# Moving the transfer of the last image group's patches ahead of the first group's gate broadcasts

**Profile.** One profiled execution on the slowest core, in us unless ns is written; L12 is line 12 of the kernel. 1 busy time (PEld: TensorE's weight loads), 2 busy tenths in 40 slices (PEclk: granted clock), 3 DMA queues, 4 the chain that ended last, 5 costly groups with the idle time before them and its releaser, 6 DMA issues.

```text
span 254.0 us, 4370 instructions
## 1 busy us (share of the span) xinstructions
PE 241.0 (95%) x1508; PEld 220.9 (87%) x1508; DVE 191.3 (75%) x490; ACT 150.8 (59%) x311; POOL 17.9 (7%) x29
## 2 busy tenths in 40 slices
PE   8789789899999999999999999999999999999994
PEld 6676367677588898999999999999999999999993
DVE  5489988999989999999797799877423275854542
ACT  2698979978769998754776961436531442132220
POOL 6100302003101000101100001010000010000000
PEclk9999999999999999999999999999999999999999
DMA  6957290000000341000005510000254000015410
GB/s 170 321 199 294 86 283 22 0 3 0 0 3 13 100 102 44 0 3 0 1 6 153 177 59 1 1 3 0 73 174 138 25 3 0 1 36 100 100 32 27
DMA packets 13165, 17.46 MB, mean 69 GB/s; under 512 B 2359, under 2 KB 11224, under 8 KB 13016
## 3 DMA queue, kind: packets, MB, share of 16 engines
q1 hardware_dynamic: 12872, 17.08, 22.2%
q10 hardware_dynamic: 272, 0.11, 0.2%
HBM read 16.20 MB, written 0.99 MB: 68 GB/s over the span
## 4 chain that ended last, share of the span: by engine, by line
PE 67%; DVE 5%; SPq 5%; ACT 4%; issue 3%; DMA 2%; DVEq 0%
PE PG L978 17%; PE PA L998 17%; PE PG L980 11%; PE PF L998 6%; SPq L343 5%; PE PQ L978 3%; PE PX L1029 2%; PE PQ L980 2%; PE PG L1149 1%; PE PG L1148 1%; DMA pat<-in_patches 1%; PE PF L1013 1%; PE PF L988 1%; DVE stack L692 1%; PE PX L978 1%
## 5 line engine op out<-in xcount | busy, mean ns | idle before, releaser
L584 ACT ACTIVATE act<-PG,columns 128x222 f32<-128x222 f32 (+3 forms) x56 | 28.4, 507 | 58.5 <-PE PG L980 55.1
L978 PE MATMUL PG<-stack,hi_egu 128*128 128x222 f32 (+1 forms) x288 | 62.2, 324 | 0.0
L927 DVE SCALAR_TENSOR_TENSOR hid<-PG,columns,act 128x222 f32<-128x222 f32 (+1 forms) x52 | 27.2, 524 | 29.5 <-PE PG L980 25.0
L998 PE MATMUL PA<-w_ed,hid 128*124 128x192 f32 (+1 forms) x240 | 46.2, 327 | 0.3 <-DVE hid L936 0.3
L978 PEld LDWEIGHTS PG<-stack,hi_egu 128*128 128x128 f32 x288 | 45.6, 190 | 0.7 <-DVE hid L927 0.2
L980 PE MATMUL PG<-stack,lo_egu 128*128 128x222 f32 (+1 forms) x192 | 42.7, 304 | 0.0
L998 PEld LDWEIGHTS PA<-w_ed,hid 128*124 128x124 f32 (+1 forms) x240 | 38.6, 183 | 0.9 <-DVE hid L936 0.8
L980 PEld LDWEIGHTS PG<-stack,lo_egu 128*128 128x128 f32 x192 | 31.8, 190 | 0.0
L396 POOL TENSOR_TENSOR rstd<-var,minus_half 112x2 f32<-112x2 f32 (+3 forms) x12 | 13.9, 1156 | 187.6 <-DVE var L671 187.6
L998 PE MATMUL PF<-w_down,mix_hid 128*124 128x192 f32 (+1 forms) x120 | 22.8, 326 | 0.0
L936 DVE TENSOR_TENSOR hid<-hid,gates 128x222 f32<-128x222 f32 (+1 forms) x48 | 21.9, 461 | 0.9
(11 more groups left out here) (248 smaller groups left out, 441.9 us busy)
## 6 DMA issues: line engine op xcount, KB each, us to landing
gates<-in_w_egu SPq DMA_DIRECT2D x6, 512.0 KB, 5.1
gates<-c_rows SPq DMA_DIRECT2D x16, 138.8 KB, 2.8
gates<-c_rows SPq DMA_DIRECT2D x16, 92.5 KB, 2.8
gates<-c_rows SPq DMA_DIRECT2D x16, 83.2 KB, 2.6
w_ed<-in_w_ed SPq DMA_DIRECT2D x1, 1152.0 KB, 7.5
gates<-c_rows SPq DMA_DIRECT2D x16, 55.5 KB, 2.5
gates<-in_w_up SPq DMA_DIRECT2D x2, 384.0 KB, 3.9
pat<-in_patches SPq DMA_DIRECT2D x2, 370.0 KB, 3.9
```

The lines of the kernel that those rows point to most:

```text
L584: nc.scalar.activation(act[128 - gate:128, n % 2, 0:G.n], PG[0:gate, gate_bank(n), 0:G.n], ACT.Silu, bias=bias).then_inc(act_silu, 1)
L927: V_.scalar_tensor_tensor(out, PG[part, 1, 0:G.n], bias, act[part, i, 0:G.n], ALU.add, ALU.mult).then_inc(mul_done, 1)
L978: mm(out, w_hi[:, slot, cols], x[:, p, 0:G.n], start=(p == 0), stop=False, skip_group_check=True)
L998: last = mm(tile_out(P, G, t), src[:, G.ts[t]:G.ts[t] + G.tp], w, start=start and t != 1, stop=stop, skip_group_check=True)
```

**Timings so far.**

- time, median of 3 runs: 256.36 us (255.82 to 257.47)
- profiled execution: 256.1 us, its span 254.0 us
- PE busy: 241.0 us, 95% of the span
- PE weight load (PEld) busy: 220.9 us, 87%
- DVE busy: 191.3 us, 75%
- ACT busy: 150.8 us, 59%
- DMA: 17.46 MB, 22.2% of 16 engines' span in the queue of the kernel's transfers
- granted TensorE clock: 0.999 of full speed

**Task.**

```python
h = einsum('bnk,ok->bno', patches(x), W_tok)              # 32 x 36 x 192
h = concatenate([cls_tok, h], axis=1)                     # 32 x 37 x 192

# h = h + attn(layernorm(h))
k, v, sr = ln1(x) @ Wk.T, ln1(x) @ Wv.T, sigmoid(ln1(x) @ Wr.T)
x = x + sr * bi_wkv(decay / T, first / T, k, v) @ Wo.T     # scans forward and backward over the tokens
x = x + sigmoid(ln2(x) @ Wr_f.T) * (square(relu(ln2(x) @ Wk_f.T)) @ Wv_f.T)

# h = h + moe(layernorm(h))
c = top 4 of 16 experts within the top 2 of 4 groups, weights normalised, x 2.5
out_e = (silu(x @ gWg[e] + gbg[e]) * (x @ gWu[e] + gbu[e])) @ gWd[e] + gbd[e]
out = sum_e c[:, e] * out_e + shared_expert(x)
```

**Modification.** In SyncE's program the transfer of the fourth group's patches (group 3) changes places with the store and the 24 broadcasts of the first group's gates. Its own wait, for the patch matmuls of groups 0 to 2, stays as it is.

```diff
@@ -370,8 +370,8 @@
             for n in range(12, len(PIECES)):
                 piece(n)
             patches(2)
+            patches(3)
             gates_across(0)
-            patches(3)
             gates_across(1)
             store(0)
             gates_across(2)
```

**After the run.** Run time stayed within half a per cent, down by 0.32%.

| | before | after |
|---|---|---|
| median of 18 runs each | 256.53 us | 255.66 us |
| ratio, 95% interval | | 0.9968 (0.9959 to 0.9978) |
| profiled execution / its span | 256.1 / 254.0 us | 255.63 / 253.5 us |
| PE busy, share of the span | 241.0 us, 95% | 242.6 us, 96% |

The change made the kernel faster by 0.82 us (0.32% of 256.53), with an interval of 0.56 to 1.05 us. Of the 18 runs of before one took 483.31 us, for a reason that nothing here shows, and it is left out of the ratio.

The account below looks back on a forecast made before the run. TensorE was taken to bound the kernel where the change acts: 256.36 us less its 0.55 us wait gives 255.8, and VectorE may keep part, so 255.9 us. The range was 255.0 to 257.1 us.

Parts of the forecast that it names:

- The place and the mechanism: At the fourth group's patch matmuls, around 94 to 98 us: TensorE bounds the kernel, and the earlier transfer removes its waits.
- The size of the stall: TensorE's wait for the fourth group's patches: matmuls stood still for 0.55 us, the amount taken off the time.
- VectorE keeps part of the gain: Behind the fourth group's patches: VectorE, busy 13.42 of 14 us, may keep part; 255.9 us instead of 255.8.
- The broadcasts lose nothing: First group's 24 gate broadcasts on SyncE: they start as early as before, since SyncE is free before the 79.56 store.
- The way to a slower kernel: Fourth group ready earlier, engines' fixed orders lock differently, a product slips behind a scan: 1 to 3 us, 257.4 to 259.4.

**Why the prediction was right, and which term was too small.**

**The place and the mechanism: right.** The prediction said that TensorE bounds the kernel around the matmuls that read the fourth group's patches, that the transfer of these patches was its only wait there, and that an early transfer removes just this wait. The changed kernel took 255.66 us against 256.53 (ratio 0.9968, 0.9959 to 0.9978), within the range of 255.0 to 257.1 us and within 1%, as forecast. The range alone proves little: it is 2.1 us wide, for a forecast gain of 0.46 us, and would have held with no change at all. The main cause of the gain of 0.8 us is the stall of TensorE while the patches were landing, which is gone: the stretch of work around these matmuls, from one activation of ScalarE to the next, took 7.24 us before and 6.44 us after. With the patches issued ahead of only the last two of the first group's 24 gate broadcasts it took 6.44 us too (ratio to before 0.9960). With the early transfer kept and a second copy of the patches read in the old place it was 6.44 us as well (ratio 0.9957). So neither the distance of the move nor the lighter traffic has a part in it.

**The size of the stall: too small.** The term of the sum that was wrong in size is the stall. The prediction took 0.55 us, the idle time in the matmul's row, and the stall cost 0.80 us; the whole gain came out at 0.82 us where 0.46 us was forecast. The row that gives the cost nearly whole is the weight load's, with 0.84 us, as the patches are the operand that is loaded as weights. Two things are missing in the matmul's idle time. It counts from the end of the matmuls before, but without the stall the next ones start ahead of that end: in the kernel after they start at 96.54, and the row before ends at 95.57 + 1.14 = 96.71, so 0.17 us more are lost. And load and matmul both start at 97.31 before, so that the first load is no longer hidden and the group of eight matmuls takes 1.55 us instead of 1.46. Together that is 0.55 + 0.17 + 0.09 = 0.81 us. The Trainium skill, in "TensorE: Matmul & The Clock Gate", Part 2, has weight loads run ahead under the matmul before, and the trace agrees: in the kernel after the load starts at 96.38, 0.33 us ahead of the end of the row before. The weight load's row held for other stalls too. Where it showed 0.84 and 1.20 us (two executions of the kernel before) and 1.72 us (the kernel before with one small transfer added ahead of the patches), the stretch took 0.80, 1.15 and 1.67 us longer than without a stall, while the matmul's row had 0.55, 0.90 and 1.42 us.

**One execution stood for all.** The prediction read the wait from one execution. Its 0.84 us belong to a run of 256.1 us, faster than the median of 256.53. A second execution of the same kernel took 256.71 us and waited for 1.20 us. The time at which the patches land varies, and before the change this went into the time. That makes the typical gain somewhat larger than the 0.47 us between the two profiled executions (256.1 and 255.63), and it fits that the medians differ by 0.87 us. Of the 0.6 us between the two executions of the kernel before, 0.35 us are this wait. The runs point the same way: 14 of the kernel before spread over 1.47 us (255.84 to 257.31), and 15 of the two other kernels without the stall, taken with them, over 0.62 us (255.22 to 255.84). So in these runs more than half of the spread went with the stall. The changed kernel's own 18 runs do not show it as cleanly: 17 lie within 0.93 us, and one took 257.44 us at a mean granted clock of 0.949.

**VectorE keeps part of the gain: it did not.** The prediction took 0.1 us off the gain for this. But the lead of the changed kernel over the kernel before was 0.86 us right behind the patches and still 0.81 us at 231 us. What was lost in the profiled execution, 0.33 us, went at the last group's gates, where one broadcast took 3.98 us to land; two other kernels without the stall lost nothing there.

**The broadcasts lose nothing: right.** The prediction said that SyncE is free for the early issue and that the first group's gates leave as early as before. The issue went out at 46.30, 33 us ahead of the store of the gate row, and that store and the first of the 24 broadcasts start as before, within 0.1 us.

**The way to a slower kernel: did not come.** The prediction feared that the fixed orders of the engines lock differently once the fourth group's copy and statistics are ready sooner, at a price of 1 to 3 us. They were ready sooner (the copy at 98.29 instead of 99.15), and the lead stays between 0.81 and 0.86 us from 103 to 231 us.

**What to carry to other kernels.**

Where a matmul waits for the operand that is loaded as weights, read the stall from the row of the weight load, not from that of the matmul: here the first was paid to within 0.05 us and the second was short by 0.25 us. Behind such a stall on a saturated engine the time moved in full, both when the stall was taken away and when one more issue ahead of the patches made it longer. A transfer that is free to go need not go first, only soon enough: here it was enough that the last two of 24 broadcasts followed it.

**What the runs showed of the hardware that was not expected.**

With four small transfers added ahead of the patches the weight load waited for 3.74 us and the matmuls for 3.44 us. Then, about 1 us after TensorE had started again, the granted clock fell from 1.00 to 0.50 (2.4 to 1.2 GHz), stood there from 102 to 105 us and came back. That execution lost 1.6 us to this, beside the 3.7 us of the wait, and took 261.05 us (the median of the four runs is 260.37 us). With one such transfer added, and a wait of 1.72 us, the clock stayed at 1.00. The Trainium skill says, in "TensorE: Matmul & The Clock Gate", Part 1, that an idle array falls to half its clock and that activity brings it back; the trace agrees in both levels. So a wait on TensorE cost its length where it was short, and more where it was long, in one trace of each; the runs have no point between 1.72 and 3.74 us.

The length of one wait does not settle it alone. In the profiled execution of the changed kernel the clock fell at another place too, far ahead of the change, where TensorE had not waited for more than 0.61 us at once since 8.7 us. Windows of that execution (columns as above, the granted clock ahead of the DMA share):

```profile
18.00:19.00 1.00, 0.69 (x4) 0.69 (x5) 0.96 (x2) 0.94 (x5) 0.00 (x0) 0.76 0.94 304
19.00:20.00 1.00, 1.00 (x5) 0.91 (x5) 1.00 (x3) 1.00 (x4) 0.00 (x0) 0.50 0.95 340
20.00:21.00 1.00, 1.00 (x4) 0.82 (x3) 1.00 (x8) 0.68 (x2) 0.00 (x0) 0.50 0.83 340
21.00:22.00 1.00, 1.00 (x4) 0.73 (x4) 0.96 (x3) 1.00 (x3) 0.00 (x0) 0.53 0.24 94
```

The second execution of the kernel before has the same fall, from 19 to 22 us; the five other traces have the same work there at 1.00. It cost nothing that shows: at 72.77 us of the kernel before the changed kernel was 0.07 us ahead. Why it comes in some executions and not in others stays open.
